# Products of the identity by itself in TensorE's waits, in a kernel of attention, feed-forward, pair attention and two expert mixtures

**Profiler page.** One profiled execution on the slowest core, in us unless ns is written; L12 is line 12 of the kernel. 1 busy time (PEld: TensorE's weight loads), 2 busy tenths in 40 slices (PEclk: granted clock), 3 DMA queues, 4 the chain that ended last, 5 costly groups with the idle time before them and its releaser, 6 DMA issues. The chain is left out here.

```text
span 1178.3 us, 22915 instructions
## 1 busy us (share of the span) xinstructions
PE 930.9 (79%) x6194; PEld 811.2 (69%) x6194; DVE 840.3 (71%) x2304; ACT 709.6 (60%) x1593; POOL 607.5 (52%) x735
## 2 busy tenths in 40 slices
PE   3979999999999999999994416979354562199995
PEld 2758888888888989888883315779233341189995
DVE  7159989898898989889896766956158475444442
ACT  1258888888888989899892203437221122476662
POOL 4058778677676666656551062328404343434453
PEclk9889999999999999999997555979677595599998
DMA  8046666666665666666654020515491012334443
GB/s 289 9 134 181 193 169 188 179 176 192 171 175 163 207 190 190 190 181 177 175 160 166 2 76 33 154 56 177 133 403 45 29 47 86 103 52 81 74 81 41
DMA packets 110642, 162.79 MB, mean 138 GB/s; under 512 B 16089, under 2 KB 84185, under 8 KB 109498
## 3 DMA queue, kind: packets, MB, share of 16 engines
q1 hardware_dynamic: 99368, 142.16, 40.9%
q0 software_dynamic: 10560, 19.18, 7.2%
q10 hardware_dynamic: 594, 0.04, 0.0%
HBM read 110.63 MB, written 25.53 MB: 116 GB/s over the span
## 5 line engine op out<-in xcount | busy, mean ns | idle before, releaser
L1679 POOL TENSOR_SCALAR probs<-probs,inv_sum 128x1024 f32<-128x1024 f32 (+3 forms) x128 | 301.4, 2367 | 182.3 <-DVE inv_sum L1830 182.3
L1812 DVE TENSOR_TENSOR pT_lo<-t_ps,pT_hi 128x512 fp32r<-128x512 f32 (+1 forms) x320 | 202.5, 633 | 21.8 <-ACT pT_hi L1707 21.6
L1725 ACT ACTIVATE probs<-probs,neg_max 128x1025 f32<-128x1025 f32 (+7 forms) x256 | 197.6, 772 | 30.0 <-DVE neg_max L1790 28.8
L1914 PE MATMUL o_ps<-pT_hi,values 128*128 128x256 f32 x576 | 175.2, 324 | 6.5 <-DVE pT_lo L1812 4.6
L1894 PE MATMUL t_ps<-ident,probs 128*128 128x128 f32 x1152 | 179.1, 274 | 1.1 <-DVE pT_lo L1812 1.1
L1707 ACT ACTIVATE pT_hi<-t_ps 128x512 fp32r<-128x512 f32 (+1 forms) x320 | 175.1, 549 | 5.1 <-PE t_ps L1894 1.9
L1790 DVE CUSTOM_DVE_ANT_0 probs<-s_ps,bias_set,neg_null 128x512 f32<-128x512 f32 (+3 forms) x256 | 164.3, 642 | 3.1 <-PE s_ps L1863 1.1
L1894 PEld LDWEIGHTS t_ps<-ident,probs 128*128 128x128 f32 x1152 | 141.0, 140 | 31.3 <-DVE pT_lo L1812 3.1
L1915 PE MATMUL o_ps<-pT_lo,values 128*128 128x256 f32 x576 | 150.4, 281 | 0.0
L1862 PE MATMUL s_ps<-k_hi,q_hilo 128*128 128x512 f32 (+3 forms) x384 | 143.0, 372 | 7.0 <-DMA q_one<-q_hi 3.3
L1863 PE MATMUL s_ps<-k_lo,q_one 128*128 128x512 f32 (+3 forms) x384 | 134.0, 349 | 0.0
(11 more groups left out here) (304 smaller groups left out, 2085.5 us busy)
## 6 DMA issues: line engine op xcount, KB each, us to landing
bias_set<-bias_dram SPq DMA_DIRECT2D x16, 1024.0 KB, 5.3
bias_set<-bias_dram SPq DMA_DIRECT2D x16, 896.0 KB, 5.2
bias_set<-bias_dram SPq DMA_DIRECT2D x16, 768.0 KB, 5.0
bias_set<-bias_dram SPq DMA_DIRECT2D x16, 640.0 KB, 4.8
q_hilo<-q_hi SPq DMA_DIRECT2D x128, 64.0 KB, 2.1
q_hilo<-q_lo SPq DMA_DIRECT2D x128, 64.0 KB, 2.0
q_one<-q_hi SPq DMA_DIRECT2D x128, 64.0 KB, 2.0
bias_set<-bias_dram SPq DMA_DIRECT2D x16, 512.0 KB, 5.6
```

The source lines that it names most:

```text
L1679: last = pool.tensor_scalar(keys, keys, inv_sum[:, x.set, unit, h:h + 1], None, ALU.mult)
L1725: act.activation(p, p, ACT.Exp, scale=-1.0, bias=neg_max[:, x.set, row.unit, h:h + 1], accum_out=row_sum[:, x.set, row.unit, h:h + 1]).the ...
L1812: dve.tensor_tensor(pT_lo[n % 3][:, 0:count, :], t_ps[TURNS["slot", n] % 3][:, 0:2 * P * count].rearrange("p (n q) -> p n q", n=count), pT ...
L1914: pe.matmul(o_ps[row.unit], v, pT_hi[n % 3][:, m, :], start=(k + m == 0), stop=False)
```

**Starting point.**

| what | before |
| --- | --- |
| median of 3 runs (lowest, highest) | 1181.68 us (1179.69, 1181.78) |
| the profiled execution: own time, span | 1180.11 us, 1178.3 us |
| mean granted TensorE clock | 0.884 |
| busy: TensorE / VectorE / ScalarE / GpSimd | 930.9 / 840.3 / 709.6 / 607.5 us |
| 600 to 750 us: TensorE busy, granted clock | 81.75 us, 0.67 |
| 840 to 855, 900 to 915, 975 to 990, 990 to 1005 us: granted clock | 0.50, 0.54, 0.50, 0.50 |
| 1050 to 1140 us: TensorE busy, granted clock | 90.00 us, 1.00 |

**Reference program.**

```python
# layer 0
x = x + ffn0(cond0(x, bias, mask, ...))   # 16-head causal attention with bias and a null key, layer norm,
                                         # then a 256x256 product of quantised rows and ternary weights
# layer 1
def cond1(h):                             # a mixture of experts with a shared expert
    scores = softmax((h @ wt.T + cond @ wg.T) / 2)
    topk_w, topk_idx = top_k(scores, 2)
    y = sum_k topk_w[k] * expert[topk_idx[k]](h)          # (leaky(h @ gate) * (h @ up)) @ down, width 128
    return y + (leaky(h @ sw_gate) * (h @ sw_up)) @ sw_down   # shared, width 256
def ffn1(h):
    attn = attention(layernorm(h))        # over pairs: positions of the 2 batch entries, 16 heads of 16
    h1 = h + attn @ proj.T
    gate = softmax(layernorm(h1) @ router.T)
    return h1 + sum_top2 gate[e] * (gelu(layernorm(h1) @ w1[e]) @ w2[e])   # width 512
return x + ffn1(cond1(x))
```

**Patch.** A new helper issues `count` products of the identity by itself, each of 512 columns (CW), with no wait of its own. It is called at ten places of TensorE's program. Each writes a PSUM bank that is free there and that later work writes anew. No other instruction is changed.

```diff
+def idle_products(pe, ident, bank, count):
+
+    for _ in range(count):
+        pe.matmul(bank, ident, ident.unsqueeze(1).broadcast_to([P, CW // P, P]), start=True, stop=True)
...
 # program, setup
                     pe.wait_ge(const_ready, 2)
+                    idle_products(pe, ident[:], turn[1][:], 17)
                     pe.wait_ge(w_in, 48)
 # feed_forward_stage, within the loop of two rounds
                     for r in range(2):
+                        idle_products(pe, ident, x_ps[0][:], 3 if r else 13)
                         pe.wait_ge(z_ready, 2 * it + r + 1)
...
+                    idle_products(pe, ident, x_ps[0][:], 4)
                     for r in range(2):
                         pe.wait_ge(x1_ready, 2 * it + r + 1)
...
+                    idle_products(pe, ident, x_ps[0][:], 6)
                     pe.wait_ge(chosen_ready, it + 1)
 # shared_expert_stage
+                idle_products(pe, ident, g_ps[0][:], 5)
                 up(0)
 # pair_attention_stage
+                idle_products(pe, ident, x_ps[0][:], 18)
                 pe.wait_ge(loaded, LOADS)
                 with pe.Fori(0, POS) as it:
...
+                    idle_products(pe, ident, x_ps[0][:], 14)
                     for r in range(2):
                         pe.wait_ge(xh_ready, 4 * it + r + 1)
                         turn(xh, r, lambda c: (lT_ready, 4 * DC * it + c + 1) if r else None)
...
                     for r in range(2):
+                        if r:
+                            idle_products(pe, ident, x_ps[0][:], 10)
                         pe.wait_ge(xh_ready, 4 * it + 2 + r + 1)
...
+                    idle_products(pe, ident, x_ps[0][:], 6)
                     pe.wait_ge(chosen_ready, it + 1)
 # first_mixture_stage
+                idle_products(pe, ident, u_ps[1][:], 8)
                 of = experts(nc, rt, mybir.EngineType.PE)
 # second_mixture_stage
                 of = experts(nc, rt, mybir.EngineType.PE)
+                idle_products(pe, ident, o_ps[1][:], 60)
```

More of the change, by code:

```diff
@@ L555, in shared_expert_stage @@
 def shared_expert_stage(nc, sbuf, psum, sem, aps, keep, routing, routed_rows, scattered):
-    yacc, xT_hi, xT_lo, w_raw, w_in, w1_hi, w1_lo, w1_in, rows, rows_in = keep
+    yacc, xT_hi, xT_lo, w_raw, w_in, w1_hi, w1_lo, w1_in, rows, rows_in, ident = keep
     rt = routing
@@ L2226, in program @@
                                        (inputs, ff_loaded, shared_raw, shared_in, w1, w1_in), rt, routed_rows, first_scattered)
-                    shared_expert_stage(nc, sbuf, psum, sem, aps, (yacc, xT_hi, xT_lo, shared_raw, shared_in, w1_hi, w1, w1_in, rows, rows_in),
+                    shared_expert_stage(nc, sbuf, psum, sem, aps, (yacc, xT_hi, xT_lo, shared_raw, shared_in, w1_hi, w1, w1_in, rows, rows_in, ident[:]),
                                         rt, routed_rows, first_scattered)
```

**Estimate beforehand.** The prediction took TensorE's bursts that start at the lower clock after waits to be on the path: gains of 2 + 1 + 2.5 + 6.5 + 2.5 = 14.5 us, less 2 for overruns, gave 1169 us, between 1162 and 1176.

**Effect.** Slower: a run takes 4.4% more time than it did.

The changed kernel takes 1232.64 us (median of 8 runs, 1229.6 to 1235.65); the kernel before took 1180.01 us beside it. The ratio is 1.044, with a 95% interval of 1.0422 to 1.0459: 4.4%, or about 52 us, slower. The profiled execution has a span of 1227.9 us. (The diff has eleven calls of the helper; the text ahead of the prediction counts ten.)

The account below looks back on a forecast made before the run.

Parts of the forecast that it names:

- The price: Each added 512-column f32 product was taken to last 0.9 us at the lower clock or 0.45 us at the upper.
- Sixty products fit the wait of 38.72 us before the second mixture: Ahead of the second mixture, sixty products take 29 us within a 38.72 us wait and delay nothing.
- Overruns of a product or two elsewhere, 2 us: In the shorter gaps, overruns of a product or two take 2 us off the summed gains.
- The first mixture, zero: Eight products may take 7 us cold in a gap under 5 us and give back their gain: 0.
- The clock's gains, 14.5 us: Sum of gains on the path from bursts starting at the upper clock: 2 + 1 + 2.5 + 6.5 + 2.5 us.
- The shared expert: Its first dozen products, which start cold at 727.99 us, gain 2.5 us.
- Feed-forward: Gains 1 us there, since its second round waits for other engines.
- Pair attention's first turns: Gain of 2 us ahead of each round's sixteen turns, of which one needs 3.95 us.
- The router's second group in the second round: In pair attention, 2.5 us gained where the 5.77 us wait becomes a warm one.
- Setup: At the start, keys and turns lose about 3 us to the lower clock, of which 2 are gained.
- The second mixture: Its first products, cold from 1024.93 us for some 6 us, gain 2.5 us.
- The named way to the other side: Clock doesn't rise: sixty take 54 us, some 22 past the wait, kernel about 1200 us; chance of slower 0.07.

**Why the prediction was wrong.**

The prediction was 1169 us, between 1162 and 1176, with a chance of 0.07 for slower; the kernel takes 1232.6 us. The main cause is one price: the added product was taken to last 0.45 us at the upper clock and 0.9 us at the lower, and it lasts twice that. Sixty of them ran for 54.6 us where 29 us were forecast, and 220 products in all were laid into waits that hold about half of them (at half the counts, 113 products, the kernel lost nothing).

**The price (wrong, and it decides).** It was read from a row of four f32 records of 512 columns that took 1.99 us at the upper clock, as if the four were four products. The program issues two there, one for each half of the features; the trace shows an f32 product as two records. In the changed kernel 60 products are 120 records in 54.60 us, a few of them at the lower clock; 41 records in a row, from 1029.72 us on, took 17.76 us, so the record is 0.43 us from start to start and the product 0.85 us. The eight router products that the prediction read as sixteen are the same misreading; it used them for the clock's ratio alone, where it does no harm. The Trainium skill says, in "FP8 and Floating Point Precision", section "TensorE Precision Notes", that true FP32 takes four passes through the array; an estimate by that page, 4 x 512 columns at 2.4 GHz, is 0.85 us, and the trace agrees. With every count halved the kernel took 1178.2 us, and with the full counts at half the columns 1176.9 us, each against 1181 us before: the loss is the products' duration, and neither their number nor the clock.

**Sixty products fit the wait of 38.72 us before the second mixture (wrong).** The prediction named that part of the wait is over before the stage begins and did not take it off. They began 2.3 us into the stage, and the stage begins about 9 us into that wait, so 27.4 us of it were left: too few even for the 29 us forecast. They ended 27.1 us after the point where the turns stood against the start of the stage. With the sixty left out the kernel was 25.8 us faster, of the 52 lost; with the sixty alone it was 25.6 us slower than before. Thirty of them ran 28.63 us and put the turns 1.0 us back.

**Overruns of a product or two elsewhere, 2 us (wrong by the same price).** In the changed kernel's trace feed-forward lost 7.3 us between its first product and the end of its second round, and pair attention 15.0 us: its 18 and 14 products ran for 30.14 us ahead of the first turns, which moved from 865.68 to 885.20 us. Its ten products in the wait of 5.77 us, in the second round, ran for 8.83 us. In setup the first turns moved from 16.01 to 18.83 us behind 17 products, but attention started no later. One step of this kind held: the ten products in the long wait of the first round delayed nothing, as TensorE was still idle for 2.17 us behind them.

**The first mixture, zero (wrong).** The prediction took it that eight products in a gap of under 5 us win back what they delay. The 4.75 us of idle time in front of that stage are no wait for data: the first 2.43 us are a barrier in which no added product can start, and 2.3 us are left. The eight ran 7.1 us and put the turns 4.6 us back. With these eight alone the stretch up to pair attention took 1.7 to 2.7 us longer than in three kernels without them, so the warm clock gave back 1.9 to 2.9 us. By the timed runs they cost 6.1 us (4.3 to 8); where the rest arises stays open.

**The clock's gains, 14.5 us (mis-sized, even where the products fit).** With half the counts, which is the added time that the prediction had in mind, the kernel was 2.6 us faster (0.14 to 0.44%), not 12.5. Its trace shows where the forecast terms went:

- The shared expert, 2.5 forecast, none seen. Its first dozen products were warm and ended about 2 us sooner, at 731.5 us. But VectorE takes up their result only behind the routing table, which it finishes at 734.7 us here and 734.8 us before, so the next group started at 737.41 us instead of 737.53 us. The idle time in front of it was 3.15 us instead of 0.99 us, and the clock fell behind it: by 740 us the products were at 0.63 us each, before at 0.40 us.
- Feed-forward, 1 forecast: can't be told. From its first product to the second count 87.2 us passed, and 87.2 to 88.5 us in four kernels that have no added product there.
- Pair attention's first turns, 2 a round forecast. In the first round TensorE was idle for 2.05 us after the added products, the first eight turns took 1.09 us and the next eight 1.77 us: the clock fell again between them, and from the first turn to the end of both groups of key and query products 16.8 us passed, as before (16.9 us). In the changed kernel, where the turns followed the added products with no gap, it was 15.2 us: 1.7 of the 2 us came, and only behind an overrun that cost more.
- The router's second group in the second round, 2.5 forecast: it came. No idle time was left ahead of the turns, they and the 16 records of the router's products took 1.04 and 1.95 us instead of 1.97 and 3.58 us, and the trace, which ran 3.9 us behind that of before at the turns, ran 1.6 us behind it when the round's chosen rows were counted.
- Setup, 2 forecast: can't be told. The first products of keys and queries in attention start at 59.20, 61.37, 62.23 and 62.33 us in the traces of four kernels that have no added product there, and at 59.24 us in the changed kernel.
- The second mixture, 2.5 forecast: from its first turns to the end 151.6 us passed with half the counts and 151.8 us in the changed kernel, against 153.4, 154.4 and 154.6 us in three kernels with no added product there, so 1.5 to 3.0 us. With twenty-six products alone, which left 1.90 us of idle time ahead of the turns, it was 153.0 us, and the kernel as a whole was no faster (1181.6 against 1180.8 us).

**The named way to the other side** was slower for another reason: it had sixty products take 54 us because the clock would not rise. They took 54.6 us at the upper clock, all but a few records, so that the 54 us came is luck. It put their end 22 us past the wait, where 27.1 us were measured, and its time of 1200 us counted that one place alone.

**What to carry to other kernels.**

Before filling a wait with work, take the price from the same instruction at the same type, count the instructions that the program issues against the records in the trace, and measure the wait from where the filler can start, not from the last busy moment: in one idle time of 4.75 us it could start only at 2.43 us, and in that of 38.72 us only at about 11 us. A filler must end as the awaited work arrives: when it was shorter by some 2 us the clock was lost again, and each product too many delays by its length, so the net is near zero (0.3% here at best). Even a filler that ended on time did not always keep the clock. A warm burst is worth something only if no other engine sets when its result is used.

**What the runs showed of the hardware.**

- An f32 product of 512 columns is two records of 0.43 us from start to start at the upper clock, 0.85 us in all (41 records in a row took 17.76 us); at 256 columns the same 120 records took 28.7 us instead of 54.6 us.
- After 25.6 us of unbroken added products, 1.90 us and then 1.62 us of idle time around four short turns were enough for the next products to run at the lower clock (0.63 us instead of 0.39 us). With added products of 256 columns and no gap ahead of the turns, the clock fell as well, behind 1.96 us of idle time. The Trainium skill says, in "TensorE: Matmul & The Clock Gate", section "What's actually happening", that the default state is throttled and that activity releases the throttle; this trace agrees, as the clock fell after the activity thinned out.
- Unchanged stretches differ between traces by about as much as most of the gains sought: from the second count to pair attention 121.8 us in one kernel and 123.3 us in two others with the same instructions in it. Their clocks differ. In the kernel before, the granted clock was 0.59 from 730 to 735 us, in the shared expert; TensorE then waited 0.99 us for VectorE, and the clock was 1.00 from 735 to 745 us. With the sixty alone it was 0.97 from 730 to 735 us, the wait was 2.47 us, and the products behind it ran at the lower clock (0.41 us instead of 0.28 us; 0.72 granted from 735 to 740 us). So here the clock's earlier rise, with nothing added in front, went with a longer stage: 46.9 us from the second count to its last product, against 44.3 us.

```profile
736.95 0.42 PE L669 MATMUL sh_o_ps<-sh_hi,sh_h_hi 128*128 128x256 f32 x1 [2.47 <-DVE sh_h_lo L625]
737.53 0.39 PE L666 MATMUL sh_o_ps<-sh_hi,sh_h_hi 128*128 128x256 f32 x1 [0.99 <-DVE sh_h_lo L622]
```
